# Heads in a loop of eight, one reordered head boundary and three reordered queues in a fused attention and convolution kernel

**Profiler page.** How to read it: one execution, slowest core, us unless ns; L and a number is a source line. 1 busy time by engine, 2 the same in 40 slices (tenths; PEclk the granted TensorE clock), 3 DMA queues, 4 the chain that set the end, 5 groups by cost and what they waited for, 6 DMA issues and landing times. The chain is left out here.

```text
span 3123.5 us, 70746 instructions
## 1 busy us (share of the span) xinstructions
PE 2877.5 (92%) x28192; PEld 1902.7 (61%) x28192; DVE 2263.3 (72%) x3459; ACT 1460.1 (47%) x2161; POOL 1364.6 (44%) x786
## 2 busy tenths in 40 slices
PE   4799999999999997899999999999868999999999
PEld 1566565666565665677777777777744445554554
DVE  7565666566665654798998989898577778877773
ACT  2546363645555443665665656566334323332230
POOL 4041422313140402876776777777345434344340
PEclk9899999999999997999999999999979999999999
DMA  5755748475666545776767676777343433343331
GB/s 194 227 189 156 231 138 253 132 222 160 197 189 190 152 156 177 169 173 162 176 163 173 158 169 165 175 163 169 101 147 97 135 121 124 115 137 129 121 115 68
DMA packets 287994, 499.00 MB, mean 160 GB/s; under 512 B 16944, under 2 KB 192176, under 8 KB 275376
## 3 DMA queue, kind: packets, MB, share of 16 engines
q1 hardware_dynamic: 287664, 494.31, 56.6%
HBM read 268.67 MB, written 225.57 MB: 158 GB/s over the span
## 5 line engine op out<-in xcount | busy, mean ns | idle before, releaser
L1793 PE MATMUL bank<-o_XQ,o_w 128*128 128x512 f16 x2304 | 516.5, 383 | 4.0 <-POOL o_XQ L1421 4.0
L1030 POOL TENSOR_TENSOR c_Xq<-c_Pq,c_Xq 128x1088 f16<-128x1088 f32 x128 | 352.3, 2772 | 153.4 <-ACT c_Xq L1051 153.4
L1030 POOL TENSOR_TENSOR c_Xv<-c_Pv,c_Xv 128x1088 f16<-128x1088 f32 x128 | 346.9, 2740 | 127.4 <-ACT c_Xv L1051 127.4
L1793 PEld LDWEIGHTS bank<-o_XQ,o_w 128*128 128x128 f16 x2304 | 224.7, 98 | 273.0 <-issue 8.3
L118 PE MATMUL bank<-d_XH,d_wqh 128*128 128x512 f16 x768 | 295.9, 385 | 32.7 <-DVE d_G L550 14.3
L355 POOL TENSOR_TENSOR d_XH<-d_X,d_zero 128x512 f16<-128x512 f32 x64 | 81.0, 1265 | 531.5 <-PE bank L120 515.1
L348 POOL TENSOR_TENSOR d_qhl<-d_qf,d_qhl 128x512 f16<-128x512 f32 x128 | 145.5, 1157 | 360.4 <-ACT d_qhl L433 360.4
L118 PE MATMUL bank<-c_W5k,c_Xk 128*128 128x128 f16 (+1 forms) x2048 | 276.5, 207 | 25.6 <-DVE c_Xk L1104 20.1
L1104 DVE TENSOR_TENSOR c_Xk<-c_Pk,c_Xk 128x1088 f16<-128x1088 f32 x128 | 295.7, 2310 | 0.1
L119 PE MATMUL bank<-d_XH,d_wql 128*128 128x512 f16 x768 | 295.7, 385 | 0.0
L120 PE MATMUL bank<-d_XL,d_wqh 128*128 128x512 f16 x768 | 295.2, 384 | 0.0
(11 more groups left out here) (182 smaller groups left out, 8154.2 us busy)
## 6 DMA issues: line engine op xcount, KB each, us to landing
grids<-d_G SPq DMA_DIRECT2D x64, 1156.0 KB, 9.4
grids<-d_G SPq DMA_DIRECT2D x16, 2312.0 KB, 10.5
c_Pk<-grids SPq DMA_DIRECT2D x32, 1156.0 KB, 8.9
c_Pv<-grids SPq DMA_DIRECT2D x32, 1156.0 KB, 8.5
c_Pq<-grids SPq DMA_DIRECT2D x32, 1156.0 KB, 10.6
d_X<-xp SPq DMA_DIRECT2D x32, 1024.0 KB, 13.4
d_XR<-xp SPq DMA_DIRECT2D x64, 512.0 KB, 4.2
x1a<-d_XR SPq DMA_DIRECT2D x64, 512.0 KB, 5.9
```

The lines of the kernel that those rows point to most:

```text
L1030: pool.tensor_tensor(rows_of_blocks(kind, odd, i, 1), grid_rows(kind, odd, i), rows_of_blocks(kind, odd, i, 0), ALU.subtract).then_inc(spl ...
L1793: ins = nc.tensor.matmul(ps(("c", i))[:], w1[:, tap * 2 + kt, mt * 128:(mt + 1) * 128], view(XQ[par], kt * PADW * PADW + (8 * n + tap // 3 ...
```

**Starting point.**

| | value |
|---|---|
| median of 3 runs | 3122.8 us (3120.23 to 3125.26) |
| profiled execution | 3125.26 us, span 3123.5 us |
| TensorE (matmul) busy | 2877.5 us, 92% |
| VectorE busy | 2263.3 us, 72% |
| ScalarE busy | 1460.1 us, 47% |
| GpSimd busy | 1364.6 us, 44% |
| mean granted TensorE clock | 0.975 |
| DMA | 499.00 MB, mean 160 GB/s |

**Computes.**

```python
# layer 0, on group-normalised x
qkv = _conv2d(x, w_qkv)                       # 1x1
agg = _conv2d(qkv, w_dw, groups=3 * td, pad=2)  # 5x5 by channel
agg = _conv2d(agg, w_pw, groups=3 * HEADS)
ms = concatenate([qkv, agg], axis=1).reshape(B, -1, 3 * DIM, H * W).transpose(0, 1, 3, 2)
q, k, v = split(ms, 3, axis=-1); q = relu(q); k = relu(k)
v = pad(v, one column of ones)
kv = einsum('bgnd,bgne->bgde', k, v)
out = einsum('bgnd,bgde->bgne', q, kv)
out = out[..., :-1] / (out[..., -1:] + EPS)
x = x + _conv2d(out as channels, w_proj)      # 1x1
# layer 1, on group-normalised x
out = float_quantize(float_quantize(unfold(x, 3, 3)) @ float_quantize(w2.T)) + bias
x = x + out
```

**Change tried.** In `phase_conv` the 32 heads become a hardware loop of three rounds of eight heads, with the last eight written out, on every engine; waits and addresses then take their values from the loop's register. On VectorE the head sums of pair 2 stand ahead of the second low part of the next head's k rows, and ahead of the first head both shifts of k and both of v come before the first low parts. In `phase_out` the load of x is issued ahead of the load of q within a step, and ScalarE makes the high part of q two chunks ahead before the high parts of the scaled q instead of after them.

```diff
@@ phase_conv
+    ROUND = 8
@@
         def heads(e, body):
-            for h in range(HEADS):
+            with e.Fori(0, HEADS // ROUND - 1) as r:
+                for i in range(ROUND):
+                    body(e, r * (ROUND // 2) + i // 2, i % 2, r * ROUND + i, True)
+            for h in range(HEADS - ROUND, HEADS):
                 body(e, h // 2, h % 2, h, h < HEADS - 1)
@@ sync
-                for h in range(HEADS):
+                with sp.Fori(0, HEADS // ROUND - 1) as r:
+                    for i in range(ROUND):
+                        body(sp, i % 2, r * ROUND + i)
+                for h in range(HEADS - ROUND, HEADS):
                     body(sp, h % 2, h, following=h < HEADS - 1, further=h < HEADS - 2)
@@ vector
                     low_v(3)
+                    head_sums(2)
                     if following:
                         rows_low(1 - odd, h + 1, 1)
-                    head_sums(2)
                     head_sums(3)
 
-                for low in range(2):
-                    shift("k", 0, low)
+                for kind in "kv":
+                    for low in range(2):
+                        shift(kind, 0, low)
                 for i in range(2):
                     rows_low(0, 0, i)
-                for low in range(2):
-                    shift("v", 0, low)
                 heads(dve, body)
@@ phase_out, sync
                 def attend(b, par, use, i):
                     n = i // 2
+                    if i % 2 and n < NCH:
+                        load_x(b, n)
                     if i % 2 and 1 <= n <= NCH - AHEAD:
                         load_q(b, n - 1 + AHEAD)
-                    if i % 2 and n < NCH:
-                        load_x(b, n)
@@ phase_out, scalar
                     if i == 0:
                         q_high(0)
                         q_high(1)
+                    if i % 2 and n + 2 < NCH:
+                        q_high(n + 2)
                     if i % 2 == 0 and n < NCH:
...
                             act.activation(A["qhl"][n % 2][:, t, 0, :], A["qf"][n % 2][:, t, :], ACT.Copy)\
                                 .then_inc(qh_done.sem, 1)
-                    if i % 2 and i // 2 + 2 < NCH:
-                        q_high(i // 2 + 2)
```

**Predicted.** It took TensorE as the bound in the head loop, busy 793 of 825 us. Terms of 32.5 + 3 + 6 + 5 = 46 us gave about 3169 us; it predicted 3168 us, between 3146 and 3200 us.

**Effect.** Slower: a run takes 2.8% more time than it did.

The changed kernel takes 3213.07 us (median of four runs, 3200.70 to 3218.20), against 3124.03 us of the kernel before: ratio 1.0281, 95% interval 1.0248 to 1.0312, so about 89 us slower. The forecast was 3168 us, with a range up to 3200 us. The profiled executions have spans of 3219.3 and 3123.5 us, 95.8 us apart.

A forecast was written before the change was run, and what follows sets the result against it.

The forecast's parts named there:

- The head sums: Boundaries between heads: no slack before TensorE's first k matmul, which starts about 1.05 us later in 31 heads, +32.5 us.
- The loop: Head stage: the loop of eight heads adds three back edges and register values in waits, +3 us.
- The strongest way to a faster kernel: Heads: loop removes TensorE's unexplained idle time, head sums find slack elsewhere, about 3096 us; faster by over 0.2%: 0.06.
- The output stage: Output stage: q copy ahead of scaled copies, at most +6 us in image 0; later copy and held q loads, +5 us.
- The start of the head stage: Before the first head: first k rows move behind two v shifts but v rows come forward, about 0.

**Why the prediction went the right way and missed the size.**

The prediction said slower, to 3168 us; the kernel became 89 us slower, to 3213. **The main cause is the output stage: both reorderings together, with nothing else changed, cost 1.52% or 48 us.** Next come the hardware loop over the heads (0.50%, 16 us) and the head sums put ahead (0.42%, 13 us). These are 77 us. The remaining 12 us are within the uncertainty of the ratios, some 6 to 10 us for each part; they could also belong to the direct stage, whose code is unchanged but which took 1046.6 us in the one profile of the changed kernel and 1026.1 to 1035.3 us in those of the seven other kernels. Whether that comes with the change was not tested.

- **The head sums: mechanism right, size wrong.** The step was: at the boundary between heads TensorE starts on VectorE's low part with no slack, so 1.05 us is lost in each of 31 heads, +32.5 us. With that swap alone the kernel took 0.42% longer, 13 us. The boundary that was read was one of the tight ones. In 17 of the 31 of the kernel before, TensorE went from its last key-value matmul to its first k matmul in under 0.1 us, with the low part done 0.29 to 1.22 us earlier, and there the shift was partly or wholly free. The average gap grew from 0.26 to 1.00 us, which is 0.74 us a head and not 1.05. Even this is 23 us over 31 heads, and the stretch from head 1 to head 32 grew by 12.3 us only: TensorE's idle time in it grew from 36.5 to 50.2 us, so some of it elsewhere was gone. Single late heads of the kernel before, of 34 to 35 us, are fewer in that run, but what made them late was not tested.

- **The loop: the term was mis-sized.** The step put +3 us on it and counted three back edges, since the output stage already ran in such a loop without a visible stall. Three rounds have two back edges, and the heads do stall at them. With the loop alone TensorE stands idle 9.2 us at the first and 7.4 us at the second, VectorE 6.3 and 5.5 us, and the kernel took 0.50% longer. With rounds of four heads, so with six edges, it took 1.79% longer, and each added edge cost 8.2 us in the head stage: a stop of 6.1 to 7.6 us, a stretch at a granted clock of 0.50 behind it, and a second stop of 2.0 to 2.5 us in the second head. The strongest way to a faster kernel had been that the loop removes idle time that no releaser explains; from head 1 to head 32 TensorE's idle time grew instead, from 36.5 to 53.0 us. The Trainium skill, "Runtime: NRT & Kernel Launch", section on instruction fetch mechanics, says that a taken branch whose target isn't in the sequencer's window forces a fetch by DMA before the engine goes on. The trace agrees in that TensorE and VectorE both stop at the edge of the loop of eight with nothing to wait for that the profile shows: at the first edge of the changed kernel the low part that TensorE needs had ended 7.75 us before it went on. That the fetch is the cause is argued and not shown. Nor do the runs show why VectorE passes the edges of the loop of four without a stop, or why the output stage, whose images kept their 100 us across its own edges, escapes. Both stay open.

- **The output stage: this step failed.** It put +11 us on the two reorderings: 1.04 us for each copy that comes later in image 0, and 0.5 to 1 us in each other image. It named the later copy and the q load held behind the x load, but as small delays of their own, and gave the wait that they make together no price. ScalarE goes through its instructions in order, so a q copy ahead of the scaled copies also puts the arrival of its q load ahead of them. The x load waits until an output two chunks back has been added, and the q load issued behind it left, in the image that was read, 2.2 us before ScalarE wanted it, where the kernel before had 12 us. ScalarE waited 3.21 us, GpSimd got the scaled values late, TensorE idled 6.08 us, and then ran its 12 output matmuls at a granted clock of 0.50 in 5.1 us instead of 2.6. That is 6.08 + 2.5 = about 8.6 us at this place, where 0.42 us of waiting had stood before, and this image took 108.2 us instead of 100.1. The same stall, of 5.2 to 6.2 us, stands in six of the seven images beside a convolution, and the step had put 0.5 to 1 us on each. For image 0, on which it had put 6 us, the stretch that holds it grew by 1.6 us with both reorderings alone, no more than it differs between profiles of the same code. With the copy order alone the kernel took 0.56% longer (18 us), with the load order alone 0.17% (5 us), with both 1.52%. In the run with the copy order alone TensorE idled 2.3 us at this place, and the granted clock was 0.50 behind it for 3.4 us in two of the images, where with both reorderings it was 0.50 for 6.8 us in six.

- **The start of the head stage: about 0, as forecast.** The first k matmul came 29.9 us after the last matmul of the direct stage instead of 20.5, but VectorE's first split of a k result 35.2 us after it instead of 36.0; VectorE has the same four shifts and two low parts ahead of that split in either order. This is from the traces only; that part was not run by itself.

**What to carry to other kernels.**

When two in-order queues are reordered at once, ask what each moved instruction waits for and when that is issued under the other reordering: a copy put ahead brings its load's arrival ahead of everything behind it. A tight boundary read once is not a tight boundary everywhere; read all its repetitions before multiplying. Count a back edge of a hardware loop with a long body as a stop until a trace of that very stage shows otherwise; here TensorE stopped 6.1 to 9.3 us at each.

**What the runs showed of the hardware.**

A back edge in a loop of eight heads idled TensorE 7.2 to 9.3 us and one in a loop of four 6.1 to 7.6 us, while in the kernel before the two-image loop of the output stage showed no image longer than 101.0 us. After the 6.08 us of idle time in the output stage the granted clock was 0.50 over the next 5.3 us, so the idle time there cost about 40% more than itself; after 2.3 us of idle time at the same place, in an image of the run with the copy order alone, it was 1.00 over the next 2.7 us. After the 7.4 us at an edge of the loop of four it was 0.50 over the next 5.9 us. The unchanged code of the direct stage took 1026.1 to 1046.6 us in the profiled executions of the eight kernels.
